# Weighted sums two periods behind their exponentials, with the same ring of probabilities

## The chip, the cores and the metric

The kernel runs on one core of a Trainium2 chip. The metric is the device time of one execution in microseconds (us); the median of three executions is given.

## What is computed

The reference takes `x` of 4 batches x 1024 tokens x 128 channels and returns `x + attention(layernorm(x)) + ffn(layernorm(x))`, all in float32.

- Attention has 16 heads of width 8 that share one key and one value head: in each batch, 16 x 1024 query rows meet 1024 keys; softmax over the keys; the weighted values go through `Wo`.
- The ffn is a mixture of experts: 8 routed experts (top 2 of a softmax over 8 logits, at most 1280 tokens for an expert) and 2 shared ones, each `silu(x G) * (x U)` followed by a product with a third matrix.

```python
attn_weights = jnp.einsum('brd,bsd->brs', qr, k)
attn_probs = jax.nn.softmax(attn_weights, axis=-1)
attn_output = jnp.einsum('brs,bsd->brd', attn_probs, v)
...
y = jnp.einsum('neh,ne->nh', eo, comb)
sh = jax.nn.silu(x @ ws_gate.T) * (x @ ws_up.T) @ ws_down.T
```

## The kernel before, in words

**The main loop** has 256 periods `u` (`MAIN`). A period handles one group of four score chunks of 128 keys x 512 queries. There are 32 steps of 8 groups each (`GROUPS_A_STEP`); a step is 512 query columns of each of four row groups against all 1024 keys.

- TensorE (PE) writes the four score chunks of a group into PSUM (`scores`, L964, matmuls on L980). Six PSUM banks hold scores (`SCORE_BANKS`), so `scores(u + 1)` waits on L967 until 2u + 1 exponentials are done, that is until exponential 2u is.
- ScalarE (ACT) takes two chunks at once: exponential `e` reads two banks and writes two of the 14 places of the ring `probs` (L517 to L523). There are two in each period, 512 in all. On L519 it waits for its scores, on L521 for the ring: the weighted sums (`pv_done`) of the group that used these places before must be through. For exponential 2u + 1 this is group u - 3, for exponential 2u group u - 4.
- PE multiplies the probabilities of a group with the values and accumulates over the eight groups of a step in one PSUM bank (`weigh`, L984, matmuls on L995, eight instructions for a group). It waits on L987 for the two exponentials of the group. With the first group of a step it also waits on L993 until the result of the step before has been taken out of the bank (`o_taken`).
- VectorE (DVE) takes the result of a step (`take_output`, L696): a transpose out of PSUM on L699, a reciprocal and a product (L702, L706).

In period `u` PE's queue has, in this order, `scores(u + 1)`, the side task of slot 2u, `weigh(u - 1)`, and the side task of slot 2u + 1 (L1082 to L1090).

**Side work.** All that isn't attention's core (transposes, projections of keys and queries, routing, shared and routed experts, the output projection) is cut into 187 side tasks, each of them some matmuls into one PSUM bank, and a piece of DVE work that takes them out (`side_work`, L741). A planner (`place_side_work`, L66) gives each task a slot `t`; slot 2u stands ahead of `weigh` in period `u`, slot 2u + 1 behind it. A period has at most one task. The planner leaves out the slots in which a step ends (`ends_step`, L94), holds each task for two or three slots (`HOLDS`), and spreads the tasks with fixed rates. The kinds `shared` and `up` also have a tanh on ACT, which stands in ACT's queue between two exponentials of the next period (L534 to L538); `down` is followed by a store through SP's DMA queue; `out` writes the kernel's output; the gathers of POOL begin when the stores of all `down` tasks have landed.

`take_output(s)` stands in DVE's queue at slot 16(s + 1), behind the side work of all earlier slots (L873).

Of the kernel before, what the change touches and what calls it, by code (L numbers as in the profile page):

```python
# [22 lines left out]
HALVES = TOKENS // BANK  # L23
# [6 lines left out]
GROUPS_A_STEP = CHUNKS_A_STEP // CHUNKS_A_GROUP  # L30
MAIN = CHUNKS // CHUNKS_A_GROUP
SCORE_BANKS = 6
RING = 14
O_BANK, SIDE_BANK = 6, 7
SHIFT = 60.0
# [30 lines left out]
def place_side_work():  # L66

    at = {}
    fixed = []
    for b in range(1, BATCHES):
        begin = CHUNKS_A_BATCH // 2 * b
        fixed += [(begin - 62, ("keys", b, 0)), (begin - 59, ("keys", b, 1)),
                  (begin - 55, ("query", b, 0)), (begin - 51, ("query", b, 1))]
    fixed += [(70, ("norm", 0)), (171, ("norm", 1)), (CHUNKS_A_BATCH - 20, ("norm", 2)),
              (CHUNKS_A_BATCH // 2 * 3 - 12, ("norm", 3)), (CHUNKS_A_BATCH // 2 * 3 - 4, ("range",))]
    fixed = sorted(fixed)
    first = []  # L80
    for b in range(1, BATCHES):
        first += [("turn", b, 0), ("turn", b, 1), ("gate", b)]
    shared = []
    for b in range(BATCHES):
        for c in range(HALVES):
            shared += [("shared", b, c, s, q) for s in range(SHARED) for q in range(2)] + [("y", b, c, k) for k in range(2)]
    routed = []
    for n in range(ROUTED_UNITS):
        routed += [("up", n), ("down", n)]
    last = [t for pair in range(PAIRS) for t in (("mix", *divmod(pair, 4)), ("out", *divmod(pair, 4)))]  # L90
    t, ranked, routed_end, phase = 12, False, None, 0
    done, from_t, ratio = 0.0, 12, None
    while first or shared or routed or last or fixed:
        ends_step = t % 2 == 0 and t // 2 % GROUPS_A_STEP == 0  # L94
        if phase == 0 and t >= ROUTED_FROM:
            phase, done, from_t = 1, 0.0, t
            ratio = (len(shared) - KEPT) / len(routed)
        elif phase == 1 and not routed:
            phase, done, from_t = 2, 0.0, t
        if ends_step:  # L100
            t += 1
            continue
        task = None
        if first:
            task = first.pop(0)
            done, from_t = 0.0, t
        elif not ranked and t >= RANKED_FROM:
            task, ranked = ("rank",), True
        elif fixed and t >= fixed[0][0]:
            task = fixed.pop(0)[1]  # L110
        elif done <= (RATES[phase] if t >= RANKED_FROM + 8 else 0.2) * (t - from_t):
            if phase == 1:
                owed = len(shared) - KEPT > ratio * len(routed)
                of = shared if owed and len(shared) > KEPT else routed
                task = of.pop(0)
                if of is routed:
                    routed_end = t
            else:
                if phase == 2 and last:
                    pair = last[0][1] * 4 + last[0][2]  # L120
                    ready = 2 * ((pair + 1) * HALVES * GROUPS_A_STEP + 1) + 2
                    gathered = routed_end + 3 + 16 * (pair + 1) // 3
                    if last[0][0] == "out" or t >= ready and (t >= gathered or pair >= 14):
                        if pair < 12 or not shared:
                            task = last.pop(0)
                if not task and shared:
                    task = shared.pop(0)
        if task:
            at[t] = task
            done += WORK[task[0]]  # L130
            t += HOLDS[task[0]]
        else:
            t += 1
    return at


SIDE_AT = place_side_work()
SLOTS_AT = max(SIDE_AT) + 1
PERIODS = max(MAIN + 1, SLOTS_AT // 2 + 1)
GATED_AT = min(t for t in SIDE_AT if SIDE_AT[t] == ("gate", BATCHES - 1))  # L140
TURNED_AT = min(t for t in SIDE_AT if SIDE_AT[t] == ("up", 0)) - 3
RANKED_AT = min(t for t in SIDE_AT if SIDE_AT[t] == ("rank",))
# [6 lines left out]
def program(nc, x, wq_t, bq, wkv_t, bkv, bk_rows, wo_t, bo, gate_t, we_gate_t, we_up_t, we_down_t,  # L149
# [6 lines left out]
    with ExitStack() as ctx:  # L156
        def sb(name, shape, dt=f32):
            return ctx.enter_context(nc.sbuf_tensor(name, shape, dt))
# [40 lines left out]
        v_sb = sb("v_sb", [P, ALL_TILES, V_COLS])  # L199
        probs = sb("probs", [P, RING, BANK])  # L200
        hid = sb("hid", [P, 2, SHARED, BANK])
# [293 lines left out]
        def _(act):  # L495
# [21 lines left out]
            def exponentials(e):  # L517

                act.wait_ge(scores_done, e // 2 + 1)  # L519
                if 2 * e + 2 > RING:  # L520
                    act.wait_ge(pv_done, (2 * e + 1 - RING) // CHUNKS_A_GROUP + 1)  # L521
                s, to = 2 * e % SCORE_BANKS, 2 * e % RING
                nc.scalar.activation(probs[:, to:to + 2, :], ps[:, s:s + 2, :], ACT.Exp, bias=-SHIFT).then_inc(exp_done, 1)  # L523
# [9 lines left out]

            for u in range(PERIODS + 1):  # L534
                for h in range(2):
# [8 lines left out]
        def _(dve):  # L544
# [185 lines left out]
            def turn_tokens(n):  # L730

                e, at = divmod(n, UNITS_PER)
                if n == 0:
                    dve.wait_ge(first_tokens_in, 4 * 16)
                else:
                    dve.wait_ge(tokens_in[e % 2], 4 * 16 * (e // 2 + 1))
                if n >= 2:
                    dve.wait_ge(side_written, USE["up", n - 2] + 1)
                nc.vector.transpose(turned[:, n % 2, :], tokens[:, e % 2, at * UNIT:(at + 1) * UNIT]).then_inc(tokens_turned, 1)  # L739
# [112 lines left out]
            def other_norms():  # L852
                dve.wait_ge(x_in, 16 * (BATCHES - 1))
                for b in range(1, BATCHES):
                    step(variance(b, range(TILES)))
                    yield
                    aggregate(b)
                    yield
                inverse_root(1, BATCHES)
                yield  # L860
                for b in range(1, BATCHES):
                    normalise(b, range(TILES))
                    yield

            before, routes, slots = other_norms(), routing(), give_slots()
            for u in range(PERIODS):
                for h in range(2):
                    t = 2 * u + h
                    if t in SIDE_AT:
                        side_work(SIDE_AT[t])  # L870
                    if u == MAIN - 1 and h == 1:
                        add_results(PAIRS - 1)
                    if h == 0 and u and u % GROUPS_A_STEP == 0:  # L873
                        take_output(u // GROUPS_A_STEP - 1)
                    if t == TURNED_AT:
                        turn_tokens(0)
                    next(before, None)
                    for _ in range(0 if t % (2 * GROUPS_A_STEP) == 0 else 2):
                        if t > GATED_AT:
                            next(routes, None)  # L880
                        if t > RANKED_AT:
                            next(slots, None)
# [53 lines left out]
        def _(pe):  # L936
# [27 lines left out]
            def scores(u):  # L964
# [13 lines left out]
                for g in range(GROUPS):  # L978
                    rows = slice(32 * g, 32 * g + 32)
                    last = nc.tensor.matmul(ps[:, (4 * u + g) % SCORE_BANKS, :], keys[rows, b % 2, c * P:(c + 1) * P],  # L980
                                            queries[rows, pair % 8, half * BANK:(half + 1) * BANK], start=True, stop=True)
                last.then_inc(scores_done, 1)

            def weigh(q):  # L984
                s, c = divmod(q, KEY_CHUNKS)
                b = s // (4 * HALVES)
                pe.wait_ge(exp_done, 2 * q + 2)  # L987
                if c == 0:
                    pe.wait_ge(v_ready, b + 1)
                    if s == 0:  # L990
                        pe.wait_ge(consts, 1)
                    if s:
                        pe.wait_ge(o_taken, s)  # L993
                for g in range(GROUPS):
                    last = nc.tensor.matmul(ps[32 * g:32 * g + 32, O_BANK, :], v_sb[:, b * TILES + c, :],  # L995
                                            probs[:, (4 * q + g) % RING, :], start=c == 0, stop=c == KEY_CHUNKS - 1)
                last.then_inc(pv_done, 1)
# [83 lines left out]
            pe.wait_ge(q_taken, 2)  # L1081
            for u in range(PERIODS):  # L1082
                if u + 1 < MAIN:
                    scores(u + 1)
                if 2 * u in SIDE_AT:
                    side_matmuls(SIDE_AT[2 * u])
                if 0 < u <= MAIN:
                    weigh(u - 1)
                if 2 * u + 1 in SIDE_AT:
                    side_matmuls(SIDE_AT[2 * u + 1])  # L1090

# [81 lines left out]
```

## Time and profile before

| | us |
|---|---|
| median of 3 runs | 571.13 |
| lowest and highest | 570.5 and 571.3 |
| the profiled execution | 570.83 |
| its span, first to last instruction | 569.1 |
| PE matmul busy in the span | 515.4 |
| PE weight load busy | 182.5 |
| ACT busy | 505.5 |
| DVE busy | 269.5 |

Busy times are unions of an engine's instructions; PE's ends are modelled, so its gaps are read from start to start. Idle time counts only on the engine that sets the pace. The granted TensorE clock is 0.966 on average: it is at one half in some short stretches before 97 us.

### The profile page before, as it was taken

The numbers are of one execution on the slowest core, as the hardware profiler recorded it, in microseconds if no ns is written. First come the engines' busy times: TensorE is split into PE (matmuls) and PEld (weight loads), VectorE is DVE, ScalarE is ACT, GpSimd is POOL, SyncE is SP. The second block draws the span as 40 slices with busy tenths as digits, with TensorE's granted clock in tenths as the row PEclk, the third lists the DMA queues.
The fourth block names the chain that finished last, engine by engine and source line by source line (L and its number), as shares of the span: only waits on it lengthen the run. The fifth ranks groups of instructions, "written<-read, shape, count | busy, mean of one in ns | idle before, by whom it ended". The sixth has DMA issues, their size and how long they took to land. (4 is left out here: it accounts for less than half of the span.)

```text
span 569.1 us, 14507 instructions
## 1 busy us (share of the span) xinstructions
PE 515.4 (91%) x5868; PEld 182.5 (32%) x5868; DVE 269.5 (47%) x692; ACT 505.5 (89%) x592; POOL 155.8 (27%) x175
## 2 busy tenths in 40 slices
PE   3489876999999999999999999999999999999993
PEld 1123212223333333323333333323333333334331
DVE  4893786453232333365434334365434435554452
ACT  2487945889999999999999999999999999999992
POOL 2200136777774000003000000003000067777050
PEclk9788967999999999999999999999999999999997
DMA  6289225317227204106450515106500022223020
GB/s 153 58 252 285 70 69 36 65 48 184 71 54 92 33 20 81 29 20 115 103 100 20 88 30 80 30 1 96 138 21 29 21 62 77 75 79 85 10 53 27
DMA packets 97959, 42.10 MB, mean 74 GB/s; under 512 B 57057, under 2 KB 93665, under 8 KB 97889
## 3 DMA queue, kind: packets, MB, share of 16 engines
q1 hardware_dynamic: 92976, 32.53, 26.6%
q0 software_dynamic: 4096, 8.40, 5.6%
q8 instruction: 48, 0.79, 0.6%
q10 hardware_dynamic: 816, 0.21, 0.2%
q14 instruction: 23, 0.18, 0.1%
HBM read 15.88 MB, written 16.84 MB: 57 GB/s over the span
## 5 line engine op out<-in xcount | busy, mean ns | idle before, releaser
L523 ACT ACTIVATE probs<-ps 128x1024 f32<-128x1024 f32 x512 | 484.1, 1039 | 30.8 <-PE ps L980 28.8
L995 PE MATMUL ps<-probs,v_sb 128*32 128x512 f32 x2048 | 276.3, 612 | 7.7 <-DVE o_turned L699 6.1
L980 PE MATMUL ps<-queries,keys 32*128 32x512 f32 x1024 | 132.1, 505 | 17.3 <-DVE keys L595 5.1
L980 PEld LDWEIGHTS ps<-queries,keys 32*128 32x128 f32 x1024 | 50.0, 185 | 189.0 <-ACT probs L523 152.3
L491 POOL DMA_INDIRECT xs<-results_dram,info x64 | 61.3, 958 | 105.3 <-DMA results_dram<-results 68.9
L711 DVE SCALAR_TENSOR_TENSOR gated<-tanh_sb,ps 128x256 f32<-128x256 f32 x72 | 30.3, 421 | 115.0 <-ACT tanh_sb L532 110.9
L478 POOL DMA_INDIRECT slots_dram<-xs,slot_idx x64 | 64.1, 1002 | 19.4 <-issue 19.4
L995 PEld LDWEIGHTS ps<-probs,v_sb 128*32 128x32 f32 x2048 | 47.6, 109 | 62.4 <-issue 39.0
L464 POOL TENSOR_TENSOR q_sq<-q_rows 128x1024 bf16<-128x1024 f32 x4 | 8.1, 2026 | 215.5 <-DVE q_rows L767 201.2
L1002 PE MATMUL ps<-turned,routed_w 128*32 128x256 f32 x640 | 42.2, 381 | 0.2 <-DVE turned L739 0.2
L699 DVE STREAM_TRANSPOSE o_turned<-ps 128x512 f32<-128x512 f32 x32 | 22.9, 716 | 37.8 <-PE ps L995 37.7
L793 DVE COPY results<-ps 128x256 f32<-128x256 f32 x40 | 16.9, 424 | 46.8 <-PE ps L1002 46.8
L532 ACT ACTIVATE tanh_sb<-ps 128x256 f32<-128x256 f32 x72 | 29.3, 406 | 6.9 <-PE ps L1002 6.9
L1002 PEld LDWEIGHTS ps<-turned,routed_w 128*32 128x32 f32 x640 | 19.7, 109 | 26.0 <-issue 8.8
L1002 PE MATMUL ps<-routed_w,routed_hid 128*32 128x128 f32 x640 | 25.3, 276 | 0.0
L472 POOL TENSOR_TENSOR base<-base,bo_row 128x1024 f32<-128x1024 f32 x4 | 9.4, 2358 | 56.9 <-DMA base<-x 56.9
L1002 PE MATMUL ps<-xn_t,wg 128*32 128x256 f32 x256 | 20.6, 393 | 3.1 <-DVE out_sb L824 1.1
L723 DVE SCALAR_TENSOR_TENSOR base<-xs,info,base 128x128 f32<-128x128 f32 x64 | 19.6, 348 | 6.4 <-DMA xs<-results_dram,info 5.8
L1002 PEld LDWEIGHTS ps<-routed_w,routed_hid 128*32 128x32 f32 x640 | 17.0, 109 | 16.5 <-issue 11.9
L1002 PE MATMUL ps<-xn_t,wu 128*32 128x256 f32 x256 | 20.1, 387 | 0.0
L716 DVE SCALAR_TENSOR_TENSOR hid<-gated,ps 128x256 f32<-128x256 f32 x32 | 19.3, 603 | 1.1
L785 DVE TENSOR_TENSOR base<-ps,base 128x256 f32<-128x256 f32 x16 | 6.8, 424 | 26.7 <-PE ps L1002 26.7
(137 smaller groups left out, 298.5 us busy)
## 6 DMA issues: line engine op xcount, KB each, us to landing
slots_dram<-zeros SPq DMA_DIRECT2D x1, 5120.0 KB, 18.5
results_dram<-results SPq DMA_DIRECT2D x40, 128.0 KB, 1.8
xs<-slots_dram SPq DMA_DIRECT2D x28, 160.0 KB, 4.4
queries<-q_high SPq DMA_DIRECT2D x30, 128.0 KB, 2.6
queries<-q_low SPq DMA_DIRECT2D x30, 128.0 KB, 2.6
base<-x SPq DMA_DIRECT2D x64, 32.0 KB, 1.8
out<-out_sb SPq DMA_DIRECT2D x32, 64.0 KB
xs<-x SPq DMA_DIRECT2D x3, 512.0 KB, 5.5
```

Of the source, the lines that this page charges most:

```text
L478: nc.gpsimd.indirect_dma_start(slots_dram, bass.IndirectOffsetOnAxis(ap=slot_idx[:, k, j:j + 1], axis=0), xs[:, j, :], None, bounds_check= ...
L491: nc.gpsimd.indirect_dma_start(gathered[:, (pair % 2) * 4 + n, :], None, results_dram, bass.IndirectOffsetOnAxis(ap=idx[:, 2 * pair + c, 2 ...
L523: nc.scalar.activation(probs[:, to:to + 2, :], ps[:, s:s + 2, :], ACT.Exp, bias=-SHIFT).then_inc(exp_done, 1)
L532: nc.scalar.activation(tanh_sb[:, k % 2, :], side[:, 0:UNIT], ACT.Tanh, scale=0.5).then_inc(tanh_done, 1)
L699: nc.vector.transpose(o_turned[:, s % 2, :], ps[:, O_BANK, :]).then_inc(o_taken, 1)
L711: step(nc.vector.scalar_tensor_tensor(out=gated[:, k % 2, :], in0=tanh_sb[:, k % 2, :], scalar=1.0, in1=side[:, 0:UNIT], op0=ALU.add, op1= ...
L716: nc.vector.scalar_tensor_tensor(out=to, in0=g, scalar=0.5, in1=up, op0=ALU.mult, op1=ALU.mult).then_inc(side_read, 1)
L723: last = nc.vector.scalar_tensor_tensor(out=base[:, 2 * pair + c, :], in0=gathered[:, k2 * 4 + 2 * c + k, :], scalar=info[:, 2 * pair + c, ...
L793: nc.vector.tensor_copy(results[:, n % 4, :], side[:, 0:UNIT]).then_inc(side_read, 1)
L980: last = nc.tensor.matmul(ps[:, (4 * u + g) % SCORE_BANKS, :], keys[rows, b % 2, c * P:(c + 1) * P], queries[rows, pair % 8, half * BANK:( ...
L995: last = nc.tensor.matmul(ps[32 * g:32 * g + 32, O_BANK, :], v_sb[:, b * TILES + c, :], probs[:, (4 * q + g) % RING, :], start=c == 0, sto ...
L1002: last = nc.tensor.matmul(dst[32 * g:32 * g + 32, :], weights[:, 32 * g:32 * g + 32], moving, start=start, stop=stop)
```

## The change

A constant `LAG = 2` takes the place of the 1 that was written into the loops. `weigh(u - 2)` instead of `weigh(u - 1)` stands in period `u`. The ring keeps its 14 places, and the waits of the exponentials on it keep their numbers. `take_output`, the slots that the planner leaves free for it, and the time from which the planner lets the `mix` tasks go, all move by one period (two slots); two slots without routing work on DVE move likewise. So the planner gives other slots to most side tasks.

```diff
+LAG = 2
 RING = 14
...
-        ends_step = t % 2 == 0 and t // 2 % GROUPS_A_STEP == 0
+        ends_step = t % (2 * GROUPS_A_STEP) == 2 * (LAG - 1)
...
-                    ready = 2 * ((pair + 1) * HALVES * GROUPS_A_STEP + 1) + 2
+                    ready = 2 * ((pair + 1) * HALVES * GROUPS_A_STEP + LAG) + 2
...
-PERIODS = max(MAIN + 1, SLOTS_AT // 2 + 1)
+PERIODS = max(MAIN + LAG, SLOTS_AT // 2 + 1)
...
-                    if h == 0 and u and u % GROUPS_A_STEP == 0:
+                    if h == 0 and u >= GROUPS_A_STEP and u % GROUPS_A_STEP == LAG - 1:
                         take_output(u // GROUPS_A_STEP - 1)
...
-                    for _ in range(0 if t % (2 * GROUPS_A_STEP) == 0 else 2):
+                    for _ in range(0 if t % (2 * GROUPS_A_STEP) == 2 * (LAG - 1) else 2):
...
-                if 0 < u <= MAIN:
-                    weigh(u - 1)
+                if LAG <= u < MAIN + LAG:
+                    weigh(u - LAG)
```

## Rows read from the trace of the kernel before

**Rows 1.** The page's part 1: busy time, share of the span, instructions.

```profile
PE 515.4 (91%) x5868; PEld 182.5 (32%) x5868; DVE 269.5 (47%) x692; ACT 505.5 (89%) x592; POOL 155.8 (27%) x175
```

**Rows 2.** The page's part 5: busy, mean ns, idle before with its releasers.

```profile
L523 ACT ACTIVATE probs<-ps 128x1024 f32<-128x1024 f32 x512 | 484.1, 1039 | 30.8 <-PE ps L980 28.8
L995 PE MATMUL ps<-probs,v_sb 128*32 128x512 f32 x2048 | 276.3, 612 | 7.7 <-DVE o_turned L699 6.1
```

**Rows 3.** The windows view: a half-clock stretch and the routed stretch; count in brackets.

```profile
72.90:83.20 10.30, 8.07 (x46) 2.01 (x46) 8.42 (x18) 4.26 (x5) 4.27 (x2) 0.50 0.24 68
189.00:458.00 269.00, 262.22 (x3174) 94.21 (x3170) 115.22 (x261) 263.53 (x314) 9.44 (x5) 1.00 0.27 55
```

**Rows 4.** The waits, whole span: total us, times, longest us.

```profile
PEld ps L980 <- ACT probs L523: 152.3, 175, 1.7
PEld ps L995 <- ACT probs L523: 18.8, 69, 1.3
```

**Rows 5.** The timeline, periods 122 to 127, PE and ACT: start us, length us.

```profile
291.04 4.69 ACT L523 ACTIVATE probs<-ps 128x1024 f32<-128x1024 f32 x5
...
292.12 0.51 PE L980 MATMUL ps<-queries,keys 32*128 32x512 f32 x4
...
292.56 0.64 PE L1002 MATMUL ps<-routed_w,routed_hid 128*32 128x128 f32 x16
...
293.02 1.04 PE L995 MATMUL ps<-probs,v_sb 128*32 128x512 f32 x8
...
293.99 0.51 PE L980 MATMUL ps<-queries,keys 32*128 32x512 f32 x4
...
294.43 1.07 PE L1002 MATMUL ps<-turned,routed_w 128*32 128x256 f32 x16
...
295.32 1.04 PE L995 MATMUL ps<-probs,v_sb 128*32 128x512 f32 x8
...
295.58 0.43 ACT L532 ACTIVATE tanh_sb<-ps 128x256 f32<-128x256 f32 x1
295.85 4.81 ACT L523 ACTIVATE probs<-ps 128x1024 f32<-128x1024 f32 x5
...
296.29 0.51 PE L980 MATMUL ps<-queries,keys 32*128 32x512 f32 x4
...
296.73 1.06 PE L995 MATMUL ps<-probs,v_sb 128*32 128x512 f32 x8
...
297.61 0.62 PE L1002 MATMUL ps<-routed_w,routed_hid 128*32 128x128 f32 x16
...
298.16 0.50 PE L980 MATMUL ps<-queries,keys 32*128 32x512 f32 x4
...
298.59 1.07 PE L995 MATMUL ps<-probs,v_sb 128*32 128x512 f32 x8
...
299.47 1.05 PE L1002 MATMUL ps<-turned,routed_w 128*32 128x256 f32 x16
...
300.45 0.51 PE L980 MATMUL ps<-queries,keys 32*128 32x512 f32 x4
...
301.01 2.86 ACT L523 ACTIVATE probs<-ps 128x1024 f32<-128x1024 f32 x3
...
302.08 0.50 PE L980 MATMUL ps<-queries,keys 32*128 32x512 f32 x4
```

**Rows 6.** The timeline at the end: last exponentials, last weighted sums, last take_output.

```profile
551.56 6.53 ACT L523 ACTIVATE probs<-ps 128x1024 f32<-128x1024 f32 x7
...
558.14 1.06 PE L995 MATMUL ps<-probs,v_sb 128*32 128x512 f32 x8 [0.39 <-ACT probs L523]
559.27 0.72 DVE L699 STREAM_TRANSPOSE o_turned<-ps 128x512 f32<-128x512 f32 x1 [1.36 <-PE ps L995]
```

## The prediction

> **What bounds the kernel now.** I read the page's busy times first: PE 515.4 us and ACT 505.5 us of the 569.1 us span [rows 1], so two engines are nearly full and neither average tells which one leads. The windows view then shows the same within the long routed stretch: ACT 263.53 and PE 262.22 of 269 us, at full clock [rows 3]. The groups say what ACT waits for where it waits: of 30.8 us ahead of the exponentials 28.8 end with scores (L980) and none with the weighted sums (L995) [rows 2]. So the ring of 14 places costs nothing today.
>
> The timeline of five periods gives the lengths [rows 5]. For ACT: five exponentials take 4.69 us and one about 1.03, so they start (4.69 - 1.03) / 4 = 0.91 apart; a tanh adds 295.85 - 295.58 = 0.27; scores start 292.12 - 291.04 = 1.08 after the start of the exponential that they wait for; an exponential starts 301.01 - 300.45 = 0.56 after its scores do. For PE, start to start: scores to `weigh` 0.44 (296.29 to 296.73); `weigh` to the next scores 0.97 (293.02 to 293.99); a `down` adds 0.46 (292.12 to 293.02 less 0.44) and an `up` 0.89 (293.99 to 295.32 less 0.44), ahead of `weigh` or behind it. I take `shared`, `y`, keys and queries like `up`, `out` like `down`. An empty period is 1.41 for PE and 1.82 for ACT.
>
> Let E and F be the starts of a period's two exponentials, P that of PE's scores. Before: F = E + 0.91; next E = the later of F + 0.91 and P + 0.56; next P = the later of P + 1.41 + side work and next E + 1.08; a tanh adds 0.27 where it stands. In the window the five periods hold a `down` and an `up` ahead of `weigh`, a `down` and an `up` behind it, and an empty one. From E = 0, P = 1.08 the rules give E = 1.82, 3.64, 5.81, 7.68, 9.98. The trace repeats after 302.08 - 292.12 = 9.96 us; ACT alone would need 10 x 0.91 + 2 x 0.27 = 9.64. So PE and ACT hand the lead back and forth inside a unit, and 0.3 us of it is PE's.
>
> **The change part by part.**
>
> *The wait of `weigh` on its exponentials* becomes a period older. It gains almost nothing: `scores(u + 1)`, ahead of it in the same queue, already waits for exponential 2u, while `weigh(u - 1)` needs only 2u - 1. PE idles 7.7 us ahead of L995, 6.1 of them for `take_output` [rows 2], so at most 1.6 us can go; I count 0.
>
> *The ring.* This is the term that decides. Exponential 2u + 1 needs the weighted sums of group u - 3. They ran in period u - 2 and will run in period u - 1, the very period that ends when this exponential should start. ACT gets a new wait: F = the later of (E + 0.91) and (P of the period before + 0.44 + side work ahead of `weigh` + 1.06 for `weigh` itself [rows 5] + 0.05 for the release) = P + 1.55 + side work ahead. The 0.05 is 0.56 less the 0.51 of the scores [rows 5]. Queued behind this wait on ACT are all later exponentials and tanhs, and behind them PE's scores.
>
> Behind empty periods P is 1.08 after E, so `weigh` releases the ring 2.63 after E, and ACT wants it at 2.73: 0.10 to spare. Any task ahead of `weigh` is more than that. The cases:
>
> - The five-period unit: `down` ahead of `weigh`: F = 1.08 + 1.55 + 0.46 = 3.09 instead of 2.73, next E = 4.00. `up` ahead: P = 2.95, F = 2.95 + 1.55 + 0.89 = 5.39 instead of 5.18, next E = 6.30. The `down` behind costs nothing (F = 7.21), nor does the `up` (E = 8.12, F = 9.03). The empty period gives E = 10.24, F = 11.23, 0.08 late, and the second pass comes to 10.27. Cost: 10.27 - 9.98 = 0.29.
> - A `shared` ahead of `weigh`, a `shared` behind it in the next period, an empty period: E = 6.24 before; F = 3.52, E = 4.43, 6.52 after. Cost 0.28.
> - A `shared` (or `y`) ahead of `weigh` between empty periods: E = 3.94 before, 4.43 after. Cost 0.49, the most for one task.
> - A task behind `weigh` between empty periods: P = 3.38, the next E = 3.94 either way, and its F comes at 3.38 + 1.55 = 4.93 instead of 4.85. Cost 0.08.
>
> *How many.* The planner's rules (L66 to L134) with the diff's two edits give the same 187 tasks, of which 66 stand ahead of `weigh` (85 before). Runs of periods with tasks, separated by empty periods, number 60: 43 with a task ahead of `weigh`, 17 without; 5 of the 43 are lone `shared` or `y`, and 10 are just the five-period unit. Sum: 5 x 0.49 + 38 x 0.29 + 17 x 0.08 = 2.5 + 11.0 + 1.4 = 14.9 us. The 0.29 is the value worked out for the commonest run; runs of other make-up take it by likeness. Bounds: 60 x 0.08 = 4.8 us if every run is as cheap as the one without a task ahead; 66 x 0.49 = 32 us if each task ahead is as dear as a lone one.
>
> *Step ends.* `take_output` moves one period later on DVE, past the side work of two slots; it issues no DMA. `weigh` of its last group moves too, so the distance stays: DVE starts 0.07 after `weigh` ends and takes 0.72 [rows 6], and with a release of 0.05 the next `weigh` may start 0.84 after the last one ended. On PE the gap is 1.82 - 1.06 = 0.76 behind an empty period and 1.41 - 1.06 = 0.35 where PE runs through. So a step end holds `weigh` by 0.08 to 0.49; before, PE's spare time covered that, now the ring feels it, less the 0.10 to spare. I take 0, since behind an empty period this covers 0.08 and a task in between covers more; 31 x 0.49 = 15 us is the other end.
>
> *Planner.* Most tasks move by one slot, the last `down` from slot 404 to 403, the last tasks before the end from 505 to 501. SP's stores, POOL's gathers and PE's matmuls are the same in number and nearly in order. In the last stretch the pairs of `mix` and `out` nearly all move behind `weigh`, where a run costs 0.08, counted above. I count 0. *Half clock.* Where the granted clock is 0.50 [rows 3] PE's lengths double and PE leads through; the ring's release then follows PE's pace and costs nothing extra. I count nothing extra there.
>
> *The ends.* In the first periods the ring is empty. At the end the last exponential ends at 551.56 + 6.53 = 558.09 and `weigh` starts at 558.14 [rows 6]; with the change three groups instead of two are left in PE's queue when the scores run out, but two of them fit under the last exponentials. 0.
>
> The sum is 14.9 us on the profiled execution's 570.83 us: 585.7; that execution stands 0.3 under the median, so I say 586.0.
>
> *A rule that speaks against this cost.* The trace has the unit at 9.96 where ACT alone needs 9.64 [rows 5], so PE leads in part of each unit. The Trainium skill (Perfetto Trace Analysis, Identifying the Most-Contended Engine) says that matmul busy time is a poor measure of TensorE's headroom and that weight-load busy time is one of two better ones. By that PE, with weight loads at 32% [rows 1], would have much room, and the sum would be 0 instead of 14.9.
>
> **The rivals.**
>
> *Faster: waits of the weighted sums go.* The waits view puts 18.8 us in 69 waits of `weigh`'s weight loads on exponentials [rows 4]. If those held PE, they go with the older group: 571.1 - 18.8 = 552.3. It decides if PE's matmuls really start earlier for it. Against: the weight load is a side pipe of PE, and the matmuls of the same line idle at most 1.6 us for exponentials [rows 2]. Chance 0.03.
>
> *No change: the ring's release stays ahead of ACT.* If PE has room, each `weigh` is through before exponential 2u + 1 is due: 571.1. It needs the release 0.36 to 0.52 earlier than the ends in the trace say, since a `down` ahead of `weigh` makes F late by 0.36 and an `up` by more. Against: 9.96 against 9.64. This is also what the Trainium skill's rule above would make of it. Chance 0.05.
>
> *Slightly slower: ACT catches up.* If PE has less to do than the modelled ends say, each run costs the 0.08 of the cheapest kind: 571.1 + 4.8 = 575.9. Chance 0.12.
>
> *Much slower: step ends reach the ring.* Each of 31 step ends adds its 0.49: 586 + 15 = 601. For it: DVE is also busy with side work there. Against: mostly a task or an empty period stands between. Chance 0.12.
>
> **How the numbers follow.** The forecast has 0.68. The range takes in the small and the large case and is cut at 576 below and 601 above; what is left out is 0.08 of no change or faster and the outer halves of the two others, together under 0.2. About 0.2% is what a measurement of this kernel can tell from no change. Slower: 0.68 + 0.12 + 0.12 = 0.92; same 0.05; faster 0.03.
>
> **What would show it.** ACT's groups should show exponentials that wait for L995, which none do now, some 60 times or more and up to half a microsecond each; the unit of `down`, `up`, `down`, `up` should repeat after about 10.27 instead of 9.96 us; idle time of PE ahead of L980 should grow. PE's wait on exponentials ahead of L995 should stay under 2 us. I am wrong if the waits on L995 are missing (no change), if the weight-load waits vanish and the time falls (faster), or if the idle time is ahead of L995 with DVE as releaser (step ends).

## The result, and the profile after

| | us |
|---|---|
| kernel before, median of 4 runs beside it | 570.93 |
| changed kernel, 4 runs | 581.02, 581.91, 585.29, 586.11 |
| its median | 583.6 |
| ratio to before, with 95% interval | 1.0222 [1.0168, 1.0276] |
| its profiled execution, and the span of that | 581.02, 579.3 |

The change makes the kernel slower by 12.7 us in medians and by 10.2 us from one profiled span to the other (569.1 to 579.3). Two of the ten runs of ring16 below (579.56 and 580.72 us) count as slow executions and are left out of its median and ratio. All line numbers of the changed kernel are one higher than before: the exponentials stand on L524, the weighted sums on L996, the scores on L981, `take_output` on L700 and the matmuls of side tasks on L1003.

The page of the changed kernel, its busy times and the three groups that answer to [rows 1, 2] (busy us, mean ns | idle us before them, main releaser):

```profile
PE 514.8 (89%) x5868; PEld 182.7 (32%) x5868; DVE 264.2 (46%) x692; ACT 511.7 (88%) x592; POOL 154.7 (27%) x175
...
L524 ACT ACTIVATE probs<-ps 128x1024 f32<-128x1024 f32 x512 | 489.5, 1032 | 39.0 <-PE ps L996 21.8
L996 PE MATMUL ps<-probs,v_sb 128*32 128x512 f32 x2048 | 274.1, 608 | 2.2 <-ACT probs L524 1.4
L981 PE MATMUL ps<-queries,keys 32*128 32x512 f32 x1024 | 131.7, 503 | 33.0 <-ACT probs L524 22.7
```

The instructions are the same in number, and one exponential is no longer than before (1032 ns against 1039 [rows 2]). What differs is the idle time: the exponentials wait 39.0 us instead of 30.8, and the main releaser is now L996, the weighted sums, which did not occur in that place [rows 2]. ACT's busy time grew by 6.2 us as well, 5.4 of it with the exponentials (484.1 to 489.5): those that follow each other directly overlap a little, starting 0.91 us apart at a length of about 1.03 [rows 5], and one that waits does not. The scores in turn wait 22.7 us for exponentials; their group idled 17.3 us in all before.

The waits view of the changed kernel, whole span (total us, times, longest us):

```profile
PE ps L981 <- ACT probs L524: 22.7, 57, 1.2
ACT probs L524 <- PE ps L996: 21.8, 50, 2.2
...
ACT probs L524 <- PE ps L981: 11.1, 9, 4.7
...
PEld ps L996 <- ACT probs L524: 9.2, 31, 1.7
```

The second row is the new wait on the ring; the wait on scores fell from 28.8 us [rows 2] to 11.1. A wait of several semaphores is put down to the last, so part of the new wait only took the old one's name: 21.8 us of idle time is not 21.8 us of loss. The weight-load waits, 18.8 us in [rows 4], halved, and the kernel did not gain by it.

The windows view of the changed kernel, the long routed stretch (busy us of PE, PEld, DVE, ACT, POOL, then the granted clock):

```profile
189.00:458.00 269.00, 255.85 (x3054) 91.12 (x3050) 110.73 (x254) 258.28 (x303) 8.86 (x4) 1.00 0.26 55
```

Against [rows 3] both full engines do less in the same 269 us: 303 ACT instructions instead of 314, 3054 matmuls instead of 3174. Neither is full, and by the waits above each waits for the other.

The timeline of the changed kernel, the same `down`, `up`, `down`, `up` unit as [rows 5], PE and ACT (start us, length us, idle before):

```profile
292.02 5.08 ACT L524 ACTIVATE probs<-ps 128x1024 f32<-128x1024 f32 x5
...
293.53 0.64 PE L1003 MATMUL ps<-routed_w,routed_hid 128*32 128x128 f32 x16
...
295.52 1.07 PE L1003 MATMUL ps<-turned,routed_w 128*32 128x256 f32 x16
...
296.41 1.04 PE L996 MATMUL ps<-probs,v_sb 128*32 128x512 f32 x8
...
297.58 4.69 ACT L524 ACTIVATE probs<-ps 128x1024 f32<-128x1024 f32 x5 [0.20 <-PE ps L996]
...
302.42 1.04 ACT L524 ACTIVATE probs<-ps 128x1024 f32<-128x1024 f32 x1
```

Two things are to be seen. The unit repeats after 302.42 - 292.02 = 10.40 us, where it took 9.96 before. And behind the `up` that stands ahead of `weigh` ACT waits for the weighted sums: they end at 296.41 + 1.04 = 297.45, and the exponential starts at 297.58, 0.13 us later.

**Where the time went, by stretch.** I took the start of the first exponential of periods 0, 48, 64, 80, 192 and 255 in each trace (23.44, 142.21, 174.82, 206.94, 432.03 and 556.14 us before; 22.66, 136.23, 171.03, 205.03, 437.58 and 566.47 after). The forecast column splits my 14.9 us by where the runs of tasks lie, for 80 to 192: 21 x 0.29 + 7 x 0.08 = 6.7.

| periods | before | after | after less before | forecast | ring16 less before |
|---|---|---|---|---|---|
| 0 to 48 | 118.8 | 113.6 | -5.2 | +3.7 | -4.6 |
| 48 to 64 | 32.6 | 34.8 | +2.2 | +1.5 | 0.0 |
| 64 to 80 | 32.1 | 34.0 | +1.9 | +1.5 | +2.7 |
| 80 to 192 | 225.1 | 232.6 | +7.5 | +6.7 | -0.1 |
| 192 to 255 | 124.1 | 128.9 | +4.8 | +1.5 | +4.3 |

With 0.8 us less ahead of period 0 and 0.1 less behind period 255 this makes up the 10.2 us. The last column is of the first experiment below. In the rows 48 to 64 and 80 to 192 nothing is left of the loss when the ring has two more places: these are the ring's alone.

### The profile page after: what moved, and what is told of

Read it like the earlier page. It is cut to its first block and busy times, and to the rows that moved or that the text cites. A ratio compares the mean times of both kernels' runs of the same rounds, so it can differ in the third digit from the quotient of the medians.

```text
span 579.3 us, 14508 instructions
## 1 busy us (share of the span) xinstructions
PE 514.8 (89%) x5868; PEld 182.7 (32%) x5868; DVE 264.2 (46%) x692; ACT 511.7 (88%) x592; POOL 154.7 (27%) x175
## 5 line engine op out<-in xcount | busy, mean ns | idle before, releaser
L524 ACT ACTIVATE probs<-ps 128x1024 f32<-128x1024 f32 x512 | 489.5, 1032 | 39.0 <-PE ps L996 21.8
L996 PE MATMUL ps<-probs,v_sb 128*32 128x512 f32 x2048 | 274.1, 608 | 2.2 <-ACT probs L524 1.4
L981 PE MATMUL ps<-queries,keys 32*128 32x512 f32 x1024 | 131.7, 503 | 33.0 <-ACT probs L524 22.7
L981 PEld LDWEIGHTS ps<-queries,keys 32*128 32x128 f32 x1024 | 49.7, 184 | 191.0 <-ACT probs L524 164.3
L996 PEld LDWEIGHTS ps<-probs,v_sb 128*32 128x32 f32 x2048 | 46.8, 109 | 60.9 <-issue 46.4
L1003 PE MATMUL ps<-turned,routed_w 128*32 128x256 f32 x640 | 42.4, 382 | 0.6 <-DVE turned L740 0.5
L700 DVE STREAM_TRANSPOSE o_turned<-ps 128x512 f32<-128x512 f32 x32 | 22.8, 714 | 35.5 <-PE ps L996 35.5
L794 DVE COPY results<-ps 128x256 f32<-128x256 f32 x40 | 16.9, 423 | 37.1 <-PE ps L1003 37.0
L1003 PEld LDWEIGHTS ps<-turned,routed_w 128*32 128x32 f32 x640 | 19.2, 109 | 26.5 <-issue 13.1
L1003 PE MATMUL ps<-routed_w,routed_hid 128*32 128x128 f32 x640 | 25.3, 276 | 0.3
L724 DVE SCALAR_TENSOR_TENSOR base<-xs,info,base 128x128 f32<-128x128 f32 x64 | 19.6, 348 | 11.8 <-DMA xs<-results_dram,info 11.2
L1003 PE MATMUL ps<-xn_t,wg 128*32 128x256 f32 x256 | 20.6, 394 | 2.7 <-DVE out_sb L825 2.5
L1003 PEld LDWEIGHTS ps<-routed_w,routed_hid 128*32 128x32 f32 x640 | 17.1, 109 | 17.3 <-issue 10.8
L1003 PE MATMUL ps<-wd,hid 128*32 128x128 f32 x512 | 18.4, 287 | 4.3 <-DVE hid L717 3.5
L1003 PE MATMUL ps<-xn_t,wu 128*32 128x256 f32 x256 | 20.0, 384 | 0.0
```

The lines of the kernel that those rows point to most:

```text
L700: nc.vector.transpose(o_turned[:, s % 2, :], ps[:, O_BANK, :]).then_inc(o_taken, 1)
L724: last = nc.vector.scalar_tensor_tensor(out=base[:, 2 * pair + c, :], in0=gathered[:, k2 * 4 + 2 * c + k, :], scalar=info[:, 2 * pair + c, ...
L794: nc.vector.tensor_copy(results[:, n % 4, :], side[:, 0:UNIT]).then_inc(side_read, 1)
L1003: last = nc.tensor.matmul(dst[32 * g:32 * g + 32, :], weights[:, 32 * g:32 * g + 32], moving, start=start, stop=stop)
```

## The experiments

All of them in one table; the ratio is to runs of the kernel before that were measured beside it. Their median was 571.2 us for ring16, ring10, plan_only and lag_only, 569.66 for the two bias kernels, ring16_g5 and after_swap, and 569.77 for the last kernels, from before_add2 on. The stretches are of the profiled execution.

| kernel | median us | ratio, 95% interval | 0-48 | 48-64 | 64-80 | 80-192 | 192-255 |
|---|---|---|---|---|---|---|---|
| before | 570.93 | 1 | 118.8 | 32.6 | 32.1 | 225.1 | 124.1 |
| changed | 583.6 | 1.0222 [1.0168, 1.0276] | 113.6 | 34.8 | 34.0 | 232.6 | 128.9 |
| ring16 | 572.36 | 1.0024 [0.9993, 1.0054] | 114.2 | 32.6 | 34.8 | 225.0 | 128.4 |
| ring10 | 586.49 | 1.028 [1.0248, 1.0312] | 118.0 | 35.4 | 33.5 | 233.2 | 127.6 |
| plan_only | 580.63 | 1.0177 [1.015, 1.0204] | 118.9 | 33.3 | 33.2 | 229.3 | 126.1 |
| lag_only | 591.02 | 1.0366 [1.0293, 1.0438] | 117.3 | 36.8 | 33.4 | 232.2 | 132.3 |
| before_bias | 570.64 | 1.0013 [0.9989, 1.0036] | 117.0 | 32.6 | 34.0 | 225.1 | 123.8 |
| after_bias | 587.49 | 1.0339 [1.0263, 1.0415] | 117.3 | 34.8 | 34.0 | 232.5 | 129.4 |
| ring16_g5 | 568.28 | 0.9986 [0.9961, 1.0011] | 112.3 | 32.6 | 37.8 | 225.1 | 123.6 |
| after_swap | 580.97 | 1.0202 [1.0141, 1.0264] | 118.1 | 34.6 | 33.6 | 231.2 | 128.8 |
| before_add2 | 571.64 | 1.002 [1.0004, 1.0036] | 113.8 | 32.6 | 39.6 | 225.1 | 124.0 |
| after_add2 | 580.31 | 1.0194 [1.0164, 1.0224] | 110.9 | 34.8 | 35.3 | 232.5 | 128.6 |
| ring16_g5_add2 | 567.46 | 0.9962 [0.9942, 0.9982] | 110.8 | 32.6 | 37.3 | 225.1 | 124.2 |
| after_g5 | 580.3 | 1.0216 [1.0172, 1.0261] | 114.0 | 34.8 | 34.0 | 232.5 | 126.9 |

### ring16: the change with a ring of 16 places

```diff
-RING = 14
+RING = 16
...
-        zeros = sb("zeros", [P, EMBED])
...
-        o_turned = sb("o_turned", [P, 2, BANK])
+        o_turned = sb("o_turned", [P, 1, BANK])
...
+        zeros = results[:, 0, 0:EMBED]
...
-        gated = sb("gated", [P, 2, UNIT])
+        gated = sb("gated", [P, 1, UNIT])
```

The room for two places comes from buffers that become single; the indices into them change with them.

> LAG 2 as in the change, but a ring of 16 places (room made by one buffer less for o_turned and gated, and zeros inside results). Exponential 2u + 1 then needs the sums of group u - 4, which ran in period u - 2, as before the change. Theory (the ring's wait is the cost): ACT's idle time ahead of the exponentials ended by the weighted sums falls from 21.8 us to under 3, the unit of down, up, down, up repeats after 9.96 us again, and the time falls by about 16, to 563 to 571 us, at or under the kernel before. Rival (the planner's other slots are the cost): the time stays at 579 to 587 us.

The page of ring16, the groups of exponentials and weighted sums:

```profile
L524 ACT ACTIVATE probs<-ps 128x1024 f32<-128x1024 f32 x512 | 484.1, 1035 | 25.7 <-PE ps L981 23.7
L996 PE MATMUL ps<-probs,v_sb 128*32 128x512 f32 x2048 | 274.4, 609 | 3.3 <-DVE o_turned L700 2.6
```

No wait of an exponential on the weighted sums is left; the idle time is the scores' again, as in [rows 2], and the unit of `down`, `up`, `down`, `up` takes 9.96 us again (scores at 291.17 and 301.13). The periods 48 to 64 and 80 to 192 take 32.6 and 225.0 us, as before the change to within 0.1. So the two periods of lag cost nothing there in themselves, and the 2.2 + 7.5 = 9.7 us of the changed kernel in these stretches are the ring's. In medians, each against the kernel before beside it, the change costs 12.7 us and ring16 1.2, which leaves 11.5 for the ring. The time came out 1.4 us above the top of the expected range: there is a second loss of 4.3 us in the last stretch, and one of 2.7 us in periods 64 to 80, which the ring does not explain.

Where the loss in periods 64 to 80 arises can be read in ring16, from a timeline of DVE, one of POOL, and the waits view of 137 to 438 us:

```profile
176.87 3.43 DVE L707 TENSOR_TENSOR mixed<-o_turned,o_inv 128x128 f32<-128x128 f32 x1
...
178.24 1.90 POOL L467 TENSOR_TENSOR k_sq<-k_rows 128x1024 bf16<-128x1024 f32 x1
...
PE ps L1003 <- DVE hid L717: 2.6, 1, 2.6
```

A product of `take_output` that takes 0.29 us elsewhere lasts 3.43 us, until POOL's squares end (176.39 to 180.14), and PE idles 2.6 us for what DVE does next. The changed kernel has no such instruction in that stretch; its exponentials wait 1.5 us for the weighted sums there. So its own +1.9 us in periods 64 to 80 is by its trace the ring's as well (1.5 were forecast, and ring10 below, with no other change, loses 1.4).

### ring10: the kernel before with a ring of ten

```diff
-RING = 14
+RING = 10
...
-        probs = sb("probs", [P, RING, BANK])
+        probs = sb("probs", [P, 14, BANK])
```

> The kernel before, LAG 1 and its own slots, with a ring of 10 places (the tile keeps its size). Exponential 2u + 1 then needs the sums of group u - 2, which run in period u - 1: the change's tightness with nothing else moved. Theory: ACT waits for the weighted sums 50 times or more, and since 85 tasks instead of 66 stand ahead of the sums the cost is above the change's 16 us from 125 us on: 586 to 596 us. Rival (planner or moved step ends): 570 to 572 us.

The waits view of ring10, the exponentials on the weighted sums:

```profile
ACT probs L523 <- PE ps L995: 32.7, 61, 3.3
```

A group takes four places, so ten places with a lag of one period leave the same distance as 14 with a lag of two. Without any change to lag or plan the stretches 48 to 64 and 80 to 192 become 35.4 and 233.2 us, 2.8 and 8.1 us more than before and close to the changed kernel's. Its time, 586.49, is at the low end of the expected 586 to 596, far from the 570 to 572 of the rival. The distance in the ring, not the lag, is what costs.

### plan_only and lag_only: one part of the change alone

plan_only has the loops of before and only the planner's two edits:

```diff
-        ends_step = t % 2 == 0 and t // 2 % GROUPS_A_STEP == 0
+        ends_step = t % (2 * GROUPS_A_STEP) == 2
...
-                    ready = 2 * ((pair + 1) * HALVES * GROUPS_A_STEP + 1) + 2
+                    ready = 2 * ((pair + 1) * HALVES * GROUPS_A_STEP + 2) + 2
```

> The loops of before (LAG 1, ring of 14) with the slots that the changed planner gives. Theory: no waits on the ring; the steady part costs what it did before, and if the gain before 100 us comes from the slots, 563 to 568 us, otherwise 569 to 573. Rival (the planner's slots are the cost): 580 us or more.

lag_only is the changed kernel with these two lines as before:

```diff
-        ends_step = t % (2 * GROUPS_A_STEP) == 2 * (LAG - 1)
+        ends_step = t % (2 * GROUPS_A_STEP) == 0
...
-                    ready = 2 * ((pair + 1) * HALVES * GROUPS_A_STEP + LAG) + 2
+                    ready = 2 * ((pair + 1) * HALVES * GROUPS_A_STEP + 1) + 2
```

> LAG 2 in the loops and take_output one period later, ring of 14, with the slots of the planner before. Theory: the ring's wait costs as in the kernel with 10 places, 585 to 597 us, less some 5 us if the early gain comes with the lag. Rival (the planner's slots are the cost): 570 to 573 us.

The waits view of plan_only:

```profile
ACT probs L523 <- PE ps L980: 35.0, 40, 7.6
...
PE ps L995 <- DVE o_turned L699: 17.7, 23, 5.2
```

The waits view of lag_only:

```profile
ACT probs L524 <- PE ps L996: 36.1, 59, 4.0
...
PE ps L996 <- DVE o_turned L700: 7.2, 6, 2.6
```

I had taken plan_only for a neutral shuffle of slots; it costs 9.4 us (580.63 against 571.2), missed the expected 563 to 573, and has the 580 or more of the rival that puts the cost on the planner's slots. But it is another cost than the changed kernel's: its slots are free where `take_output` does not stand, and may be taken where it does. So PE waits for `o_turned` 23 times, 17.7 us, against 6.1 us at most before [rows 2], and ACT behind it for scores, while the changed kernel's PE waits 0.5 us for `o_turned` in all. This is what the rival of the step ends describes, and it comes when the free slot is in the wrong place. lag_only has the same fault in the changed loops: 591.0, within the expected range and 7.4 us above the changed kernel. The two edits belong together, and neither experiment prices the planner by itself; they show what the moved free slot is worth.

### before_bias and after_bias: the additions of the bias put later

The first 48 periods had become 5.2 us shorter, which I had not foreseen. DVE's routing chain (up to the last cast into `pack`) ended at 91.94 us before and at 85.56 after, and some of its instructions stretch while POOL adds `bo` to `base`. Both kernels were given, ahead of POOL's additions, the wait for the slot numbers of the tokens (`slots_ready`), which the chain has ready some 3 us before its end:

```diff
+            pool.wait_ge(slots_ready, 1)
             for b in range(BATCHES):
                 pool.wait_ge(base_in[b], 16 * 16)
...
-            pool.wait_ge(slots_ready, 1)
             pool.wait_ge(zero_filled, 16)
```

> The kernel before, with POOL waiting for slots_ready ahead of its four additions of bo to base instead of behind them, so that none of them overlaps DVE's routing chain (four did, and DVE instructions of 0.2 to 0.4 us took 2.0 to 2.5 us there). Theory (the time won before 100 us comes from fewer such overlaps): the chain ends about 8 us earlier, the time falls to 562 to 567 us. Rival (the overlap is harmless, or the lag itself wins the time): 570 to 573 us.

> The changed kernel with the same move of POOL's additions. Three overlaps with 4.8 us in all can go, against four with 8.2 us before. Theory: 577 to 581 us, and the distance to the kernel before with the same move is 14 to 17 us, more than the 12.4 us of the change itself, because the early gain was an accident of these overlaps. Rival: the distance stays at 12 us or less.

Both missed their times; before_bias has the 570 to 573 of its rival. The additions now start at 83.3 and 81.3 us and run one behind the other into what DVE still does then: four DVE instructions stretch to between 1.1 and 2.4 us in either kernel, where it was four in the kernel before and three in the changed one, and the chain ends at 90.5 and 88.7 us. The edit moved the collision instead of removing it, and so tells nothing of what the stretches cost. It does make the early stretch nearly equal in both kernels (117.0 and 117.3), and with that the two stand 16.9 us apart in medians, where 14 to 17 were expected.

### before_add2 and after_add2: two of the four additions behind the scatters

```diff
-            for b in range(BATCHES):
+            def add_bias(b):
...
+            add_bias(0)
+            add_bias(1)
...
+            add_bias(2)
+            add_bias(3)
             square_rows(1)
```

> The kernel before with POOL's additions of bo to base for batches 2 and 3 moved behind its 64 scatters, so that two of the four cannot meet DVE's routing chain and the scatters start as soon as the slots are known. Theory (the time of the first 48 periods follows the end of the routing chain, and each overlap of an addition with it costs some 2 us): the chain ends 4 to 6 us earlier than 91.9 us, the scatters follow, and the time falls to 564 to 568 us. Rival (the early time follows the lag or something else): 569 to 571 us.

> The changed kernel with the same move. Its runs fell into two groups, 581 to 582 and 585 to 586 us. Theory (the groups are runs with three and with four overlaps in the routing chain): the runs now lie within 2 us of each other, at or under the lower group, 577 to 582 us, and stand 13 to 17 us above the kernel before with the same move. Rival: still two groups 4 us apart.

In the kernel of before, with its lag of one, the chain now ends at 87.88 us and the first 48 periods take 113.8 us, as short as in the changed kernel (113.6). So such a gain in the early stretch needs no second period of lag. But the time did not fall: 571.64, ratio 1.002, since periods 64 to 80 became 39.6 us. The timeline of before_add2 there, DVE, then POOL (the lines of DVE are six higher than before):

```profile
173.16 0.25 DVE L708 RECIPROCAL o_inv<-o_turned 128x16 f32<-128x16 f32 x1
173.45 6.06 DVE L712 TENSOR_TENSOR mixed<-o_turned,o_inv 128x128 f32<-128x128 f32 x1
179.43 0.41 DVE L717 SCALAR_TENSOR_TENSOR gated<-tanh_sb,ps 128x256 f32<-128x256 f32 x1
...
170.94 4.72 POOL L473 TENSOR_TENSOR base<-base,bo_row 128x1024 f32<-128x1024 f32 x2
175.62 1.89 POOL L464 TENSOR_TENSOR q_sq<-q_rows 128x1024 bf16<-128x1024 f32 x1
177.47 1.89 POOL L466 TENSOR_TENSOR k_sq<-k_rows 128x1024 bf16<-128x1024 f32 x1
```

The same product of `take_output` lasts 6.06 us here, from inside POOL's second addition to the end of its squares: one run of POOL over wide operands, with no gap in it. PE then idles 5.22 us for DVE. The gain of 5 us was given back at a later place. after_add2 came out at 580.31, within the expected 577 to 582, its runs 3.3 us apart where 2 were expected. Its distance to before_add2 is 8.7 us instead of 13 to 17: in the profiles before_add2 lost 7.5 us in periods 64 to 80 and after_add2 3.2, and the early stretch of after_add2 is 2.9 us shorter still.

### after_swap: the ring's wait ahead of the scores' wait

```diff
-                act.wait_ge(scores_done, e // 2 + 1)
                 if 2 * e + 2 > RING:
                     act.wait_ge(pv_done, (2 * e + 1 - RING) // CHUNKS_A_GROUP + 1)
+                act.wait_ge(scores_done, e // 2 + 1)
```

> The changed kernel with the two waits of an exponential in the other order, the ring's first and the scores' last. In the changed kernel an exponential starts 0.13 us after the weighted sums end and 0.05 after its scores end. Theory (the wait that stands last costs more, since it is an instruction of its own): the 0.13 falls to about 0.05 and the time by 2 to 5 us. Rival (0.13 is how late the sums' signal comes after the modelled end): no change, 581 to 586 us.

The timeline of after_swap, the same unit:

```profile
297.16 2.90 ACT L524 ACTIVATE probs<-ps 128x1024 f32<-128x1024 f32 x3
299.13 1.04 PE L996 MATMUL ps<-probs,v_sb 128*32 128x512 f32 x8
300.24 1.94 ACT L524 ACTIVATE probs<-ps 128x1024 f32<-128x1024 f32 x2 [0.19 <-PE ps L996]
...
307.43 1.02 ACT L524 ACTIVATE probs<-ps 128x1024 f32<-128x1024 f32 x1
```

The weighted sums end at 300.17 and the exponential starts at 300.24, 0.07 us later instead of 0.13, and the unit repeats after 307.43 - 297.16 = 10.27 us. Between 137 and 438 us the traces have 47 such waits of more than 0.06 us in either kernel, with medians of 0.13 and 0.07. The scores, whose wait now stands second, pay for it: where they end the wait, the exponential starts 0.11 us after their end (seven times) instead of 0.05. The Trainium skill (Perfetto Trace Analysis, Identifying Dependency Chains) says that an instruction that waits for several engines may get separate semaphore instructions ahead of it; these traces agree in that the order of the two waits alone moves the start by 0.06 us. The price of the ring in the two clean stretches falls from 9.7 to 2.0 + 6.1 = 8.1 us. The median is 2.6 us below the changed kernel's, in the expected 2 to 5, but the two ratios, 1.0202 and 1.0222, overlap in their intervals: the gain is shown in the stretches, not in the whole time.

### ring16_g5, after_g5 and ring16_g5_add2: the `mix` tasks two slots later

```diff
-                    gathered = routed_end + 3 + 16 * (pair + 1) // 3
+                    gathered = routed_end + 5 + 16 * (pair + 1) // 3
```

> The kernel with LAG 2 and a ring of 16, with the planner's gate for the mix tasks two slots later (routed_end + 5 instead of + 3), so that PE asks for each pair of gathered rows later. Theory (the last 64 periods lose 4 us because mix and out stand too close behind POOL's gathers of 1.26 us each, and POOL then waits for DVE's additions): from period 192 to the end 124 to 126 us instead of 128.4, POOL's waits on DVE inside the stretch vanish, the time falls by 2 to 4 us to 569 to 572. Rival (the lag itself costs there): no change, 573 us.

> The changed kernel, ring of 14, with the mix gate two slots later and nothing else. Theory (of the 16.6 us that the change loses from period 48 on about 4 are a wait for POOL's gathers): periods 192 to 255 take 124.5 to 127 us instead of 128.9, less than the full 4 because some mix tasks now stand ahead of the weighted sums; the time is 579 to 583 us. Rival: no change from 581 to 586 us and 129 us in that stretch.

> LAG 2, ring of 16, the mix gate two slots later, and POOL's additions for batches 2 and 3 behind the scatters. Theory (in the kernel without that move PE waited 6 us at period 71 for the first routed tokens, since POOL's scatters ended at 181 us): the scatters end near 170 us, the wait goes, the time is 560 to 566 us, under both kernels. Rival: 567 to 570 us.

These test the loss in the last stretch. The timeline of POOL in the changed kernel, its gathers of results (idle before, and for what):

```profile
479.80 0.95 POOL L492 DMA_INDIRECT xs<-results_dram,info  x1 [0.66 <-DVE base L724]
481.05 0.95 POOL L492 DMA_INDIRECT xs<-results_dram,info  x1 [0.30 <-issue]
...
495.92 0.95 POOL L492 DMA_INDIRECT xs<-results_dram,info  x1 [1.30 <-DVE base L724]
...
512.03 0.95 POOL L492 DMA_INDIRECT xs<-results_dram,info  x1 [1.29 <-DVE base L724]
```

The gathers run 1.25 us apart, four for a pair of token tiles. The changed plan hands the pairs' `mix` and `out` tasks out in bunches, and POOL waits for DVE to have added an earlier pair's rows (L724), which frees the buffer, at 479.80, 495.92 and 512.03. So the cycle takes 16.1 us, where twelve gathers without such a wait take 12 x 1.26 = 15.1. ring16 has the same waits, at 472.82, 488.90 and 505.09; the kernel before has none between 470 and 515 us. What the slower gathers do to PE stands in the waits from 440 to 560 us, two rows of ring16 and one of ring16_g5:

```profile
DVE base L724 <- DMA xs<-results_dram,info: 11.6, 6, 3.6
...
PE ps L1003 <- DVE out_sb L825: 3.8, 4, 1.6
...
DVE base L724 <- DMA xs<-results_dram,info: 3.5, 1, 3.5
```

In ring16 DVE waits 11.6 us for gathered rows (5.8 in the kernel before), and PE 3.8 us for DVE behind it (1.1 before). In ring16_g5, with the same single buffers as ring16, the first wait is 3.5 us and the second is gone.

With the gate two slots later the last stretch falls from 128.4 to 123.6 us with the ring of 16, and from 128.9 to 126.9 with the ring of 14 (after_g5 has 580.3 us, within its 579 to 583): the loss was the plan's. It goes with PE's wait for DVE, which is gone in after_g5 too, rather than with POOL's waits alone: of these ring16_g5 keeps one short one (0.80 us), where none was expected, and after_g5 five. Behind the plan's loss the ring's own price of 126.9 - 123.6 = 3.3 us shows, which the slower gathers had covered; ring10, with the slots of before, has 3.5 us there.

ring16_g5 is level with the kernel before (568.28 against 569.66, 0.7 us under the expected 569 to 572), though it loses 5.7 us in periods 64 to 80, where the routed tokens come late behind POOL's scatters: PE waits 3.3 us for them. ring16_g5_add2 is the only version clearly under the kernel before, by 2.3 us or 0.4% (567.46 against 569.77, ratio 0.9962 [0.9942, 0.9982]). It missed its range by 1.5 us, in the 567 to 570 of its rival: the scatters end at 168 us and the wait for tokens is gone, but the product of `take_output` now lasts 4.27 us beside POOL, and the same periods cost 37.3. Its profile wins 8.0 us before period 48, where before_add2 wins 5.0 with a lag of one, and nothing in the clean stretches: no gain of the lag itself is shown.

## Why the prediction came out as it did

The time, 583.6, lies 2.4 us from the 586.0 forecast. The deciding step stands; three smaller steps do not. That the time came so near is luck in part: the last stretch lost 4.8 us where 1.5 were forecast, the first 48 periods won 5.2 us where a loss of 3.7 was forecast, and the two nearly cancel.

**The ring: right in its mechanism, mis-sized in one term.** The wait is new, it is where the step put it, and it goes when two places are added. The term that was off is the release of 0.05 us, worked out from the scores [rows 5]: it measured 0.13, in the median of 47 waits. The rules of the prediction, run again with 0.13, give 10.43 for the unit (10.40 measured), and with the 0.07 of after_swap 10.31 (10.27 measured). In the periods 48 to 64 and 80 to 192, which other effects leave alone, the forecast was 1.5 + 6.7 = 8.2 us; the changed kernel lost 9.7, after_swap 8.1. The waits view has 50 exponentials that wait for L996, where I had said 60 or more; it lists waits of more than 0.15 us, and the trace has 69 of more than 0.06. They last up to 2.2 us in the early stretch, where I had said half a microsecond; in the window 137 to 438 us the view lists 31 of them, of 0.7 us at most.

**The ring in the first 48 periods and the last 63: counted at 3.7 and 1.5, worth 0 and 0.5.** With the additions of the bias moved, the first 48 periods take 110.9 us with the ring of 14 and 110.8 with 16; in the last stretch the two rings differ by 0.5 (128.9 and 128.4), and by 3.3 once the plan's loss is out of the way. ACT waits for L996 there all the same, 13 times and 10.1 us up to 137 us of the trace. Something else sets the pace in these parts, and a wait beside it costs little. For the early stretch that rests on pairs of single profiles; two more pairs agree (before_bias and after_bias 117.0 and 117.3, the kernel before and ring10 118.8 and 118.0).

**Planner counted at 0: wrong.** I read the same tasks in nearly the same order and looked for no bunching. The new plan costs 4.3 us in the last stretch (ring16), by way of POOL's gathers, DVE's wait for their rows and PE's wait for DVE. This is the step that failed most clearly.

**The early stretch counted at 0: wrong by 5.2 us, the other way.** It goes with the end of DVE's routing chain. The time at half clock up to period 48 fell too, from 30.7 us to 23.9, but it does not sort the kernels: six of the profiles have 23.9 us of it, and their stretches run from 110.8 to 118.1. Where the chain ends by 87.9 us the stretch takes 110.8 to 114.0, and where it ends later 117.0 to 118.9, in twelve of fourteen profiles; ring16 (89.3 and 114.2) and lag_only (87.5 and 117.3) break the rule. before_add2 shows that the lag is not needed for it. What makes the stretch follow the chain was not shown. The profile of after_swap, at 585.22 us, has the long early stretch (118.1) in a kernel whose other runs are near 581, so I take it that the two pairs of runs of the changed kernel, 581 to 582 and 585 to 586, differ in this; that is argued, not shown. That half clock adds nothing to the ring's price fits the early stretch. PE's lengths grow a little less there than the doubling that I had counted on: a group's weighted sums took 1.94 us at half clock in ring16_g5 (at 189.22) and 1.06 at full clock.

**`weigh`'s older wait counted at 0: right.** PE's idle time ahead of L996 fell from 7.7 to 2.2 us, 1.4 of it for exponentials; the rival of the weight-load waits is out, since they halved without a gain.

**Step ends counted at 0: right for the change,** which moves the free slot along (0.5 us of waits for `o_turned`); plan_only shows the 17.7 us that come when free slot and `take_output` part. **The ends counted at 0: right,** the part behind period 255 takes 12.8 us instead of 12.9.

**The no-change rival** needed room on PE. The Trainium skill (Perfetto Trace Analysis, Identifying the Most-Contended Engine) would find it in weight loads at 32%, the same after the change (its other measure was not worked out here); the measured +2.2%, gone with two more places, speaks against that reading here.

## What to carry to other kernels

In a software pipeline a consumer that runs one period later needs a longer ring, unless the ring had that room to spare. Here two places, half a period, were enough, since only the second exponential of a period ran short. Write down for each wait which iteration releases it, and compare that release with the time at which the producer wants the place, task by task. When a schedule is shifted, check every resource that the shifted items feed in turn (here gathers on POOL with two buffers), since the same tasks in another rhythm can cost as much as the thing that was changed. And compare stretch by stretch: the 10.2 us between the two spans are, up to rounding, the sum of +9.7 and +1.9 for the ring, +4.8 at the end, -5.2 at the start and -0.9 outside the periods.

## What the runs showed of the hardware

A DVE instruction that overlaps a wide POOL addition can be held for most of its length. The timelines of the changed kernel, DVE, then POOL:

```profile
81.33 0.42 DVE L683 TENSOR_REDUCE slot<-route 128x32 f32<-128x256 f32 x1
81.78 2.02 DVE L682 TENSOR_TENSOR route<-route 128x256 f32<-128x256 f32 x1
...
81.09 2.43 POOL L473 TENSOR_TENSOR base<-base,bo_row 128x1024 f32<-128x1024 f32 x1 [5.18 <-DMA base<-x]
```

In both kernels single DVE instructions of 0.2 to 0.4 us take 1.4 to 2.5 us inside such an addition of 2.4 us, and in periods 64 to 80 a product of 0.29 us takes 3.43 us (ring16), 4.27 (ring16_g5_add2) and 6.06 (before_add2), where POOL ran several wide instructions without a gap; a reduction at 81.33 (0.42 us) and copies out of PSUM at 73.64 and 74.12 (0.43 and 0.42) inside the same additions keep their length. The Trainium skill (SBUF — State Buffer, A bandwidth-pool intuition that's wrong (but worth ruling out)) says that when GpSimd and certain DVE operations meet, one is blocked fully, as a stall and not as shared bandwidth. The traces agree with a stall: the DVE instruction ends close to POOL's last one, at 179.5 against 179.4 us in before_add2, and 83.80 against 83.52 in the changed kernel.

And the start of an ACT instruction behind its last releaser took 0.13 us with the released wait written second and 0.07 with it written first (weighted sums), or 0.11 and 0.05 (scores).
